# First node projection spread over edge loading and step layout, with relation one-hots one batch ahead

## What was changed

The stage `first_projection` is gone. A class `FirstProjection` does the same work block by block: turn a block of x (PE), copy it (now ACT instead of DVE), multiply it with the weights (PE), read the product (ACT), store it (now SP instead of ACT). Blocks 0 to 20 are done within `load_edges`, blocks 21 to 48 within `lay_out_steps`: 3 before the steps are counted, 8 before the values are expanded, 2 before the cuts are counted, 15 after it. The transposes of the laid-out values, 28 of them, go with those of blocks 35 to 48, two to a block. Code is unrolled where it was a loop.

In the second attention layer the one-hots of relations, their products and their sums are made for batch m, the next one, in place of batch b, the present one; their loads come one batch earlier too.

In the relation layer VectorE clears 12 of the accumulator's 49 blocks where it cleared 24, and ScalarE the others; the turned relations and the first scores come ahead of the clearing and of the loop weights.

```diff
+EARLY = 12
+SPLIT = 3 * NODE_U
+FILL = (24, 32, 34)
...
-        first_projection(k)
...
+class FirstProjection:
...
+    def turn(self, pe, n, loaded, more=()):
+
+        if n >= self.hi:
+            return
+        i = n - self.lo
+        if n in loaded:
+            t, v = loaded[n]
+            pe.wait_ge(self.s_x[t], v)
+        after(pe, self.s_xt, i - 1)
+        for z, (x, rows) in enumerate(more):
+            self.k.nc.tensor.transpose(self.tps[n % 2][0:rows, 2 + z, :], x, self.k.ident[:, :])
+        for c in range(2):
+            last = self.k.nc.tensor.transpose(self.tps[n % 2][:, c, :], self.xin[:, n, c * P:(c + 1) * P], self.k.ident[:, :])
+        last.then_inc(self.s_tp, 1)
+
+    def multiply(self, pe, n):
+
+        i = n - self.lo
+        pe.wait_ge(self.s_xt, i + 1)
+        after(pe, self.s_out, i - 1)
+        for c in range(2):
+            last = self.k.nc.tensor.matmul(self.ops[n % 2][:, 0:self.W], self.xt[n % 2][:, c, :], self.w[:, c, :],
+                                           start=(c == 0), stop=(c == 1))
+        last.then_inc(self.s_mm, 1)
+
+    def copy(self, act, n, more=(), s_more=None):
+
+        if n >= self.hi:
+            return
+        i = n - self.lo
+        act.wait_ge(self.s_tp, i + 1)
+        for z, (out, rows, scale) in enumerate(more):
+            self.k.nc.scalar.activation(out, self.tps[n % 2][0:rows, 2 + z, :], ACT.Copy, scale=scale).then_inc(s_more, 1)
+        after(act, self.s_mm, i - 1)
+        self.k.nc.scalar.activation(self.xt[n % 2][:, :, :], self.tps[n % 2][:, 0:2, :], ACT.Copy).then_inc(self.s_xt, 1)
+
+    def read(self, act, n):
+
+        i = n - self.lo
+        act.wait_ge(self.s_mm, i + 1)
+        after(act, self.s_st[n % NODE_U], 16 * (i // NODE_U))
+        self.k.nc.scalar.activation(self.hout[:, n % NODE_U, :], self.ops[n % 2][:, 0:D + HEADS], ACT.Copy).then_inc(self.s_ev, 1)
+        self.k.nc.scalar.activation(self.k.node_s[:, :, n:n + 1], self.ops[n % 2][:, D:self.W].rearrange("p (c o) -> p c o", o=1),
+                                    ACT.Copy).then_inc(self.s_out, 1)
+
+    def store(self, sp, n):
+
+        sp.wait_ge(self.s_ev, n - self.lo + 1)
+        sp.dma_start(rows_of(self.k.h1_d, n), self.hout[:, n % NODE_U, :]).then_inc(self.s_st[n % NODE_U], 16)
...
+        first.begin(0, SPLIT)
+        loaded = {0: (0, 16), 1: (1, 16), 7: (2, 16), 14: (3, 16)}
...
+                sp.dma_start(w[:, :, 0:D], k.a["L0_gnn_W1"].rearrange("(c p) n -> p c n", p=P)).then_inc(s_w, 16)
+                for m, n in enumerate(("L0_gnn_a1_src", "L0_gnn_a1_dst")):
+                    sp.dma_start(av[:, m, :], k.a[n].rearrange("h c -> (h c)").partition_broadcast(P)).then_inc(s_w, 16)
...
+                for n in range(SPLIT):
+                    first.store(sp, n)
+                first.stored(sp)
+                sp.wait_ge(first.s_x[4], 16)
...
+                dve.wait_ge(s_w, 48)
+                for m in range(2):
+                    link(v.tensor_tensor(wa[:, :, :], w[:, :, 0:D], av[:, m:m + 1, :].to_broadcast([P, 2, D]), ALU.mult))
+                    v.tensor_reduce(w[:, :, D + m * HEADS:D + (m + 1) * HEADS],
+                                    wa[:, :, :].rearrange("p c (h e) -> p c h e", h=HEADS), AX_X, ALU.add).then_inc(s_wx, 1)
+                    dve.wait_ge(s_wx, m + 1)
...
+                pe.wait_ge(s_ident, 1)
+                first.turn(pe, 0, loaded)
+                for n in range(SPLIT):
+                    first.turn(pe, n + 1, loaded)
+                    if n == 0:
+                        pe.wait_ge(s_wx, 2)
+                    first.multiply(pe, n)
+                    if n == SPLIT - 3:
+                        pe.wait_ge(s_dve, 5)
+                        pe.wait_ge(s_bad, 1)
+                        nc.tensor.matmul(total[0:1, 0:1], bad[:, :], ones[:, :], start=True, stop=True).then_inc(s_tot, 1)
+
+            @block.scalar
+            def _(act):
+                first.load(act, 0, 0, 1)
+                first.load(act, 1, 1, 7)
+                first.load(act, 2, 7, 14)
+                first.load(act, 3, 14, 21)
+                first.load(act, 4, 21, 28)
+                first.copy(act, 0)
+                for n in range(SPLIT):
+                    first.copy(act, n + 1)
+                    first.read(act, n)
...
+                first.load(sp, 0, 28, 35)
+                first.load(sp, 1, 35, 42)
+                first.load(sp, 2, 42, NB)
+                places = (("dst", k.dlo_d), ("et", k.elo_d), ("first", k.cut_d[0]), ("last", k.cut_d[1]))
+                m = 0
+                for n in range(SPLIT, NB):
+                    first.store(sp, n)
+                    while m < 4 and (m + 1) * NCH <= 2 * (n + 1 - rest_from):
+                        x, d = places[m]
+                        sp.wait_ge(s_tc, (m + 1) * NCH)
+                        sp.dma_start(d.rearrange("(c p) e -> p c e", p=P), turned[x][:, :, :]).then_inc(s_out, 16)
+                        m += 1
+                first.stored(sp)
                 sp.wait_ge(s_out, 64)
 
...
+                def project(lo, hi):
+                    for n in range(lo, hi):
+                        first.turn(pe, n + 1, loaded, to_turn(n + 1))
+                        first.multiply(pe, n)
+
+                first.turn(pe, SPLIT, loaded)
+                project(SPLIT, FILL[0])
...
+                project(FILL[0], FILL[1])
...
+                project(FILL[1], FILL[2])
...
+                project(FILL[2], NB)
...
+                first.copy(act, SPLIT)
+                for n in range(SPLIT, NB):
+                    if n == SPLIT + 3:
+                        act.wait_ge(s_fill, 4)
+                    first.copy(act, n + 1, turned_to(n + 1), s_tc)
+                    first.read(act, n)
...
-def first_projection(k):
...
-                    if C == 1 and exists(batch(q, r, -1)):
-                        load_types(j - 1)
+                    if C == 1:
+                        load_types(j)
...
-                        if C == 1 and exists(b):
+                        if C == 1 and exists(m):
                             if u == 5:
-                                rel_away(b, 0)
+                                rel_away(m, 0)
                             if u == 7:
-                                rel_hot(b, 0)
+                                rel_hot(m, 0)
                             if u == 9:
-                                rel_away(b, 1)
+                                rel_away(m, 1)
                             if u == 11:
-                                rel_hot(b, 1)
+                                rel_hot(m, 1)
...
-                        if C == 1 and exists(before) and u == 2:
-                            rel_values(before)
+                        if C == 1 and exists(b) and u == 2:
+                            rel_values(b)
...
-                        if C == 1 and 11 <= u <= 14 and exists(b):
+                        if C == 1 and 11 <= u <= 14 and exists(m):
                             if u == 11:
-                                pe.wait_ge(s_ehot, 2 * number(b) + 2)
-                                after(pe, s_rel, number(b))
+                                pe.wait_ge(s_ehot, 2 * number(m) + 2)
+                                after(pe, s_rel, number(m))
                                 settled(pe, k.passed)
...
-                zeros = k.iota_row[:, 0:RW_COLS].unsqueeze(1).to_broadcast([P, NB - NB // 2, RW_COLS])
-                nc.scalar.activation(acc[:, NB // 2:NB, :], zeros, ACT.Copy, scale=0.0).then_inc(s_zero, 1)
+                zeros = k.iota_row[:, 0:RW_COLS].unsqueeze(1).to_broadcast([P, NB - EARLY, RW_COLS])
+                nc.scalar.activation(acc[:, EARLY:NB, :], zeros, ACT.Copy, scale=0.0).then_inc(s_zero, 1)
...
+                nc.vector.memset(rows[:, :, ONES:W], 1.0).then_inc(s_zero, 1)
                 dst_hot(0)
+                dve.wait_ge(s_rt, 1)
+                nc.vector.tensor_copy(relt[:, :, :], turned_ps[:, :, :]).then_inc(s_rc, 1)
+                dst_score(0)
+                rest_of_score(0)
+                nc.vector.memset(acc[:, 0:EARLY, :], 0.0).then_inc(s_zero, 1)
+                dve.wait_ge(s_wr, 1)
+                nc.vector.tensor_copy(wr[:, :, :].rearrange("p r d -> p (r d)"),
+                                      turned_ps[:, :, :].rearrange("p q n -> p (q n)")).then_inc(s_wrc, 1)
                 dve.wait_ge(s_wl, 32)
...
-                nc.vector.memset(acc[:, 0:NB // 2, :], 0.0).then_inc(s_zero, 1)
-                nc.vector.memset(rows[:, :, ONES:W], 1.0).then_inc(s_zero, 1)
-                dst_score(0)
-                rest_of_score(0)
...
-                dst_values(0, 0, U, blocks_of(k, mybir.EngineType.PE, 0))
                 pe.wait_ge(s_rin, 48)
                 for r in range(2):
                     for c in range(2):
                         last = nc.tensor.transpose(turned_ps[:, 2 * c + r, :], rel[:, r, c * P:(c + 1) * P], k.ident[:, :])
```

(148 more changed lines are left out.)

20 lines of the change are left out of this document (6 added, 14 removed).

## The program it belongs to

```python
h = (x @ W1).reshape(n, heads, ch)            # the first projection
es, ed = (h * a_src).sum(-1), (h * a_dst).sum(-1)
e = leaky_relu(es[src] + ed[dst], 0.2)
w = exp(e - segment_max(e, dst)[dst])
out = segment_sum(h[src] * (w / segment_sum(w, dst)[dst])[:, :, None], dst) + b1
h = relu(layernorm(out)); out = gat(h, W2, a2_src, a2_dst)     # second attention layer, one head
x = layernorm(x + out)
score = x[src] @ w_src + x[dst] @ w_dst + rel_emb[etype] @ w_rel     # relation layer
agg = segment_sum((x[src] + rel_emb[etype]) @ weight_neighbor * exp(leaky_relu(score, 0.01)) / ..., dst)
x = layernorm(x + relu(agg) + loop_message)
```

## Where the time went without the edit

| what | before |
|---|---|
| median of 3 runs (lowest to highest) | 3794.55 us (3793.53 to 3796.44) |
| profiled execution, its span | 3791.63 us, 3789.4 us |
| PE, DVE, ACT, POOL busy | 2784.3, 2761.9, 2523.6, 2427.1 us |
| gathers of the two attention layers (L932) | 1664, mean 969 ns |
| gathers of the relation layer (L1727) | 832, mean 969 ns |
| one-hots of relations (L951, L958 on ACT) | 104 each, mean 1986 and 1893 ns |
| granted TensorE clock, 0 to 40, 75 to 110, 110 to 140 us | 0.99, 0.63, 0.98 of full speed |

### Profiler output for the unedited kernel

The page is one execution under the profiler, slowest core; times in us unless marked ns, Lnnn a source line. Parts: engine busy times, 40 slices in busy tenths (PEclk is TensorE's granted clock), DMA queues, the critical chain, the costliest instruction groups (busy, mean ns, idle before and its releaser), DMA issues. The chain is left out here.

```text
span 3789.4 us, 79488 instructions
## 1 busy us (share of the span) xinstructions
PE 2784.3 (73%) x12202; PEld 1716.8 (45%) x12203; DVE 2761.9 (73%) x9300; ACT 2523.6 (67%) x7616; POOL 2427.1 (64%) x2513
## 2 busy tenths in 40 slices
PE   4657677777776457778776777756888888888888
PEld 1534444444444335555454455554344444333357
DVE  3467777777777856767676777686888888888865
ACT  0257877877877547677676676746666666666643
POOL 0177777777777037777777777505777777777730
PEclk8867776777778776776778777757999999999999
DMA  0644444444444135555554555444445445455441
GB/s 20 205 130 130 134 134 131 134 135 130 134 134 126 42 116 154 156 159 149 157 160 148 161 160 149 125 131 140 140 142 145 138 143 145 139 143 144 138 136 68
DMA packets 236154, 512.05 MB, mean 135 GB/s; under 512 B 65687, under 2 KB 128229, under 8 KB 235957
## 3 DMA queue, kind: packets, MB, share of 16 engines
q0 software_dynamic: 119808, 329.87, 31.6%
q1 hardware_dynamic: 109093, 173.78, 14.0%
q10 hardware_dynamic: 7056, 6.53, 0.5%
HBM read 476.02 MB, written 33.95 MB: 135 GB/s over the span
## 5 line engine op out<-in xcount | busy, mean ns | idle before, releaser
L932 POOL DMA_INDIRECT ring<-h_rows,idx x1664 | 1612.4, 969 | 795.4 <-issue 374.5
L1233 PE MATMUL sum<-ring,hot 128*128 128x264 f32 (+1 forms) x3328 | 1385.5, 544 | 35.0 <-ACT ring L1006 8.4
L1006 ACT ACTIVATE ring<-ring 128x64 f32<-128x64 f32 (+1 forms) x4160 | 1182.7, 364 | 0.0
L1727 POOL DMA_INDIRECT rows<-x_rows,idx x832 | 806.5, 969 | 366.2 <-issue 194.1
L1055 DVE TENSOR_TENSOR acc<-acc,sum 128x264 f32 (+1 forms) x1664 | 704.4, 423 | 433.0 <-PE sum L1233 406.3
L1947 PE MATMUL sum<-rows,hot 128*128 128x458 f32 x1664 | 804.6, 597 | 161.3 <-DVE hot L1842 156.7
L1233 PEld LDWEIGHTS sum<-ring,hot 128*128 128x128 f32 x3328 | 746.0, 255 | 214.6 <-issue 57.1
L1033 DVE TENSOR_SCALAR hot<-iota_row,dst_step 128x128 f32<-128x128 f32 x1664 | 504.9, 304 | 124.6 <-PE sum L1233 77.0
L1851 DVE TENSOR_TENSOR acc<-acc,sum 128x458 f32 x832 | 523.7, 629 | 53.3 <-DVE acc L1851 21.8
L1947 PEld LDWEIGHTS sum<-rows,hot 128*128 128x128 f32 x1664 | 289.3, 197 | 407.3 <-DVE hot L1842 187.5
L1745 ACT ACTIVATE distance<-iota_row,et_step 128x200 f32<-128x200 f32 x832 | 374.7, 450 | 26.5 <-issue 11.3
(11 more groups left out here) (278 smaller groups left out, 3095.2 us busy)
## 6 DMA issues: line engine op xcount, KB each, us to landing
dlow<-dst_local_by_step SPq DMA_DIRECT2D x156, 512.0 KB
ring<-h_rows,idx POOLq DMA_INDIRECT x1664
elow<-relation_by_step SPq DMA_DIRECT2D x52, 512.0 KB
rows<-x_rows,idx POOLq DMA_INDIRECT x832, 2.8
x_rows<-xin SPq DMA_DIRECT2D x52, 128.5 KB, 2.2
x_block<-x_rows SPq DMA_DIRECT2D x52, 128.0 KB
x_and_loop_rows<-x_and_loop SPq DMA_DIRECT2D x52, 128.0 KB
h_rows<-hout ACTq DMA_DIRECT2D x49, 130.0 KB
```

The lines of the kernel that those rows point to most:

```text
L932: pool.indirect_dma_start(out=ring[:, r * U + u, 0:D + C], out_offset=None, in_=rows_d, in_offset=bass.IndirectOffsetOnAxis(ap=idx[:, r * ...
L1006: last = nc.scalar.activation(ring[:, slot, o], ring[:, slot, o], ACT.Copy, scale=ring[:, slot, D + c:D + c + 1])
L1233: nc.tensor.matmul(ps[u % 4][:, 0:W], hot[:, u, :], ring[:, r * U + u, :], start=True, stop=True).then_inc(s_mm, 1)
L1727: pool.indirect_dma_start(out=rows[:, u, 0:D + 1], out_offset=None, in_=k.x1_d, in_offset=bass.IndirectOffsetOnAxis(ap=idx[:, u:u + 1], ax ...
```

## A guess before measuring

It took GpSimd's gather stream as the limit, so an earlier first gather moves the end. Terms 42 + 5 + 5 = 52 us off 3794.55 gave 3743 us, 8 in 10 between 3727 and 3761.

## Measured

The kernel now needs 1.2% less time.

| | before | after |
|---|---|---|
| median (lowest to highest), 4 runs each | 3795.49 us (3793.53 to 3799.91) | 3747.09 us (3745.41 to 3753.46) |
| ratio, 95% interval | | 0.988 (0.9867 to 0.9893) |
| profiled execution, its span | 3791.63 us, 3789.4 us | 3745.41 us, 3743.4 us |

The change makes the kernel 48.4 us faster by the medians, and 46.0 us by the two profiled spans. The first of these is close to the 52 us of the forecast sum, but three of its terms missed. The timeline of the changed kernel's first 135 us answers to the earlier trace rows. The columns are start, duration, engine, instruction, and in brackets the idle time and what ended it.

What follows compares the result with a forecast made beforehand.

Steps and rivals of the forecast that it cites:

- forecast sum: Whole kernel: 42 us from an earlier first gather, 5 from relation one-hots, 5 from the relation layer; 52 us off 3794.55.
- The main cause: GpSimd's gather stream, about 1.25 us a gather in all three layers: moving the first gather moves the end one for one.
- The removed stage: Projection stage between laying out and first gather: of 77.8 us about 4 stays, so removal gives back 73 us.
- The loading stage: 21 blocks added to edge loading, at a steady 1.11 us each: it ends near 40 instead of 25.2 us, plus 15.
- The laying out: 28 blocks added to laying out the steps: plus 3 us for thirteen, plus 12 to 15 for the other 15.
- Thirteen blocks in TensorE's gaps: Laying out, before the cuts are counted: thirteen blocks placed in TensorE's gaps cost plus 3 us.
- The last fifteen blocks: End of laying out: two extra transposes each, some 1.6 us, 24 us where bare transposes took 12.5; plus 12 to 15.
- the net: Projection stage removed, its blocks added to loading and laying out: first gather about 42 us earlier.
- The attention layer's tail: Second attention layer's end: ScalarE's four 1.9 us one-hot passes, made a batch earlier, hide behind gathers; 5 us off.
- The relation layer's start: Second batch of gathers, 7.77 us late behind VectorE's 9.22 us clearing: twelve blocks instead of 24 and reordering return some 5 us.
- a way to no gain at all: Both early stages: lower TensorE clock, 2.2 us a block, and DMA collisions; 3800 us. No own chance; slower overall 0.02.

## Looking back

### Why the prediction came out near, and which of its terms failed

**The main cause was right.** The kernel became faster because the gathers start earlier. The forecast was that the gathers of all three layers run at a fixed pace of 1.25 us, so that the first gather's start sets the end. The traces bear out the pace: the median distance from gather to gather is 1.25 us in each layer, before and after, and the mean 1.27 to 1.28. The rest was shown by a run: with the first projection spread over the two early stages, and nothing else changed, the first gather moved from 171.97 to 134.94 us and the kernel took 3753.77 us instead of 3793.98. That is 40.2 us (36 to 48 by the interval of the ratio), where the whole change brings 48.4 (41 to 50). The removed stage gave 73.3 us back (97.47 to 171.97 before, 133.61 to 134.83 after), as forecast (73).

**The loading stage was mis-sized: plus 29 us, not plus 15.** The forecast took the steady 1.11 us a block from a stage in which ScalarE issued each store right after its rows were ready. In the new place the stores stand in SyncE's queue behind the edge loads, of which two take 8.22 and 6.67 us to issue. The first store goes out at 26.62 us, the seven row buffers are full by then, and ScalarE waits 8.65 us. Two delays of like size lead to it. The first store is issued 8.1 us after its rows are ready at 18.53 us, and its row buffer comes free only at 35.44 us, 8.8 us after the issue and just after the last edges have landed (35.20). The trace shows 6.7 to 8.0 us from issue to landing for the stores issued from 28.5 to 31.1 us, and a median of 1.9 us for those after 41 us. TensorE falls to the lower clock in that wait, as the changed kernel's busy time by stretch shows (columns: stretch, its length, busy time of PE, its weight loads, DVE, ACT, POOL, then the granted clock, DMA share and GB/s):

```profile
28.00:36.00 8.00, 0.46 (x4) 0.14 (x1) 0.80 (x1) 0.56 (x3) 0.00 (x0) 0.67 0.45 153
36.00:41.00 5.00, 4.78 (x13) 3.75 (x14) 1.54 (x3) 2.03 (x10) 0.00 (x0) 0.50 0.25 85
41.00:52.00 11.00, 10.98 (x58) 8.69 (x57) 0.15 (x1) 6.81 (x28) 0.00 (x0) 1.00 0.33 111
```

After the wait the granted clock is 0.50 (1.2 GHz) for some 5 us and then 1.00 (2.4 GHz). With 21 row buffers instead of 7 the stage ended at 47.18 instead of 57.57 us: the wait and what follows it were worth 10.4 us, and the stage would then have grown by 18.9. Part of the other 3.9 us beyond the forecast is the first product, at 16.01 us (14.87 with 21 buffers) instead of the 8 assumed from the old stage: ScalarE issues five loads of x until 14.16 us, loads its function table for 1.28 us, and only then copies the first block. The weights, ready at 13.94 us, would have allowed it some 2 us earlier.

The Trainium skill (DMA: Bandwidth & Descriptors, section "Issuing engines are not separate DMA queues") says that starting DMAs from several engines saves only the sequencer's time to start them, usually small beside the DMA. Here that time was not small: with the stores moved to GpSimd's queue the first was issued 0.3 us after its rows were ready, instead of 8.1, the wait of 8.65 us was gone, and the laying out began 4.0 us earlier.

**The laying out was mis-sized the other way: plus 7 us, not plus 15 to 18.** Thirteen blocks in TensorE's gaps were to cost 3 us and cost nothing: from the stage's start to the first product that expands the values it is 22.99 us in both kernels (28.27 to 51.26, 57.57 to 80.56), and the transposes begin 1.8 us sooner than before (51.75 us after the start instead of 53.53). TensorE's mean granted clock over the stage rose from 0.78 to 0.93, and each of the two groups that count the cuts takes 1.56 us where one took 2.93 and the other 1.75. The last fifteen blocks were to add 12 to 15 us, although the forecast's own figures, 24 less 12.5, give 11.5. Only 14 of them carry two transposes each, and these come every 1.33 us (110.71 to 112.04), not every 1.6. From the first transpose to the last store of the laid-out steps it took 20.70 us instead of 12.35, so they added 8.35.

The two misses of these stages have opposite signs, plus 14 and minus 8 to 11, so the net was 37 us against the forecast 42. That it came so near is luck.

**The attention layer's tail was wrong: ScalarE's passes did not set it.** The forecast read ScalarE's four 1.9 us passes in the last batch as what sets the tail, and put 5 us on it. In the kernel before, ScalarE's last weighing ends at 2471.4 us and VectorE's last add at 2474.4:

```profile
2461.90 0.58 PE L1183 MATMUL turned_most<-factor,hot 1*128 1x1 f32 x2
...
2469.35 2.09 ACT L1006 ACTIVATE ring<-ring 128x256 f32<-128x256 f32 x5
...
2474.00 0.42 DVE L1055 TENSOR_TENSOR acc<-acc,sum 128x258 f32 x1 [0.21 <-DVE acc L1055]
```

With the passes gone from the last batch, ScalarE ends its work early and waits, as in the changed kernel's timelines:

```profile
2417.72 6.87 ACT L1015 ACTIVATE ring<-ring 128x256 f32<-128x256 f32 x17
...
2422.44 0.58 PE L1190 MATMUL turned_most<-factor,hot 1*128 1x1 f32 x2
2422.95 10.28 PE L1240 MATMUL sum<-ring,hot 128*128 128x258 f32 x32
...
2434.53 0.42 DVE L1064 TENSOR_TENSOR acc<-acc,sum 128x258 f32 x1 [0.21 <-DVE acc L1064]
```

The products of the last sixteen steps take 10.28 us and the last adds come every 0.63 us, as they did before. From TensorE's product of the last batch's factor (its row is in both lists) to the end of the last add it is 12.5 us in both kernels (2461.90 to 2474.42, 2422.44 to 2434.95). The passes had run in time that the other engines needed anyway. With only the relation one-hots made a batch ahead the kernel was 4.7 us faster by the medians (1 to 8), which would fit the forecast's size, but its tail of 35.3 us against 36.8 lies within what differs from trace to trace, and its profiled span is only 0.5 us shorter. Where that gain sits stays open.

**The relation layer's start was right in mechanism and near in size.** The forecast was 5 us from a shorter clearing on VectorE ahead of the first scores. GpSimd's wait ahead of the second batch fell from 7.77 to 2.80 us, and to 2.46 with only the start of this layer changed. VectorE's clearing fell from 9.22 to 4.64 us and the order changed with it; no run separates the two. ScalarE's longer clearing (14.31 us) did not undo the gain. With only this start changed, the ratio was 0.9991 (0.9981 to 1.0), so the 5 us are seen in the trace and only in part in the timing.

Between the two profiled executions the shown terms are then 37, 0 and 5 us, 42 in all, and the rest of the 46.0 is not put down to the change. So the total came nearer to the forecast 52 than its terms did, and that is luck too.

The forecast also named a way to no gain at all, with TensorE at the lower clock through both early stages and the loads and stores colliding with the edges. The first did not come: within the loading stage, once TensorE had reached the higher clock, it fell in one wait only, and over the laying out it was 0.93 in the mean. The loads did collide with the edges (these landed at 35.2 us instead of 22.1), but with 21 row buffers they landed at 36.1 and the stage still ended 10.4 us sooner, so the late edges did not by themselves set its end.

### What to carry to other kernels

When a stage's work is laid into other stages, take the pace from the new place: which queue issues its stores, what stands ahead of them there, and whether the row buffers outlast the delay until a store has landed. Work put into an engine's gaps can be free, and can even return time where it keeps TensorE at its higher clock. Before an engine's passes are moved off a tail, look whether another engine's chain of products or adds takes just as long there.

### What was not expected of the hardware

- Issuing a load can hold the engine: five loads of x kept ScalarE from 0.76 to 14.16 us, and to 21.0 us when three of them waited for the weights first. In the stretch from 10 to 16 us the DMA engines were 96% busy. The Trainium skill (Perfetto Trace Analysis, section 'What "DMA-bound" means') counts the issuing engine's sequencer, busy with DMA after DMA, as one place where a kernel is bound by DMA; the trace agrees, with 13.40 us of issues end to end on ScalarE and the first block's copy behind them.
- A load of one element to each partition took 4.29 us to issue in the kernel before, with the DMA engines 19% busy, and 6.67 us in the changed kernel, beside the loads of x. All that stood behind it in the queue waited.
- GpSimd as the issuer left 7.4 us between the last store's issue and the next stage, SyncE 5.1 us; in both the last store landed some 2 us after its issue, so the difference lies behind the landing. What the 2.3 us are was not tried.
